# The shared expert's gate and up products with the weights stationary: inner units on partitions instead of tokens

## The chip, the cores and the metric

The kernel is one program on one core of a Trainium2 chip. The metric is the device time of a run in microseconds; the number given is the median of the runs. In the core, TensorE (PE in the profile, its weight loads PEld) does matrix products and transposes into PSUM; VectorE (DVE), ScalarE (ACT) and GpSimd (POOL) work on elements; SyncE (SP) issues most of the transfers. Each engine runs its own list of instructions in order, and they meet by semaphores: an instruction that waits holds up all that stand behind it on its engine.

## The reference

A graph network of two attention layers over 1250 nodes with 768 features is followed by a mixture of experts with one shared expert that every token passes. All of it is float32. The part that the change touches, for x of 1250 x 768:

```
xt = layernorm(x)                                   # 1250 x 768
scores = softmax(xt @ gate_w + gate_b)              # 16 experts, 4 of them chosen
...
sh = silu(xt @ sWu + sbu) * (xt @ sWg + sbg)        # 1250 x 512, the shared expert
y = y + sh @ sWd + sbd                              # back to 768
```

sWu and sWg are 768 x 512 ("up" and "gate"), sWd is 512 x 768 ("down"). The routed experts compute the same form for the tokens that chose them.

## The kernel before

Tokens are cut into NT = 10 tiles of 128. The 768 features are KC = 6 chunks of 128, the 512 inner units KH = 4 chunks of 128. The program goes through stages, each a block with one list for each engine and a meeting of all engines at its end: sorting of the edges, the two graph layers (projection, edge logits, softmax, aggregation), the head, the routed experts, and the copy to the output.

The head (class Head, L1541 and on) does three things at once. First, it finishes the second graph layer for each tile: activation, three normalisations (whose square sums ScalarE makes, whose roots GpSimd works out, and whose scaling VectorE and ScalarE do), and the transposed tile xT for the products (`turn` on TensorE, `take_x` on ScalarE). Second, it makes the router's logits (`logits`, L1720 to L1729) and, once all ten tiles have theirs, the routing tables on VectorE (`tables`, a generator whose pieces are taken one for each step). The last pieces are one-hot matrices for two tiles each (`onehots`, L2151 to L2154), which TensorE sums (`sum_pairs`, L1796) into `pairs` (L2161), the list of tokens for the routed experts. Third, it runs the shared expert: for each tile i the gate product, the up product and the down product.

The order is written out by hand. Every engine runs the same loop over steps p = 0 to 29. Tile i = p // 3 has its gate in step 3i, its up in step 3i + 1; in step 3i + 2 come the multiplication for tile i and the down product of tile i - 1. Up to step FRONT = 17 each step also holds one half of the normalising work for a later tile; after it VectorE takes one piece of the tables ahead of its part for the shared expert. The chosen experts are counted by TensorE in step 22 (COUNT_AT), the pairs are summed in steps 28 to 32 (PAIRS_AT). The weights of the pairs are made ahead of the counts.

Before the change the tokens lie on partitions. In `product` a chunk of xT (128 features x 128 tokens) is the stationary operand and 512 columns of the weights move past it, six times:

```
for c in range(KC):
    last = pe.matmul(ps[:, :], self.xT[:, i, c, :], K.W[:, 0, at + c * HID:at + (c + 1) * HID], ...
```

As the biases of 512 units then run along the row, each is loaded into all partitions (256 KB) and added by VectorE (`add_gate_bias` L1975, `add_up_bias` L1980, both 128x512). ScalarE does the silu (L1884), VectorE the multiplication (L1988). The down product needs the inner units on partitions, so TensorE turns the activation with four transposes (`turn_act` L1770), and ScalarE copies them to SBUF (`take_act` L1891). The down product (L1781) follows, and VectorE adds it and the down bias to the token rows (`add_y` L1993, L1995). psG, psU, psA and the bank of the router's logits are one PSUM bank each, psX and psY two.

The shared expert's weights and biases are loaded by SyncE in the softmax stage of the second layer (`shared_weights`, L1526). SyncE writes the finished rows to memory (L1656) and, once the tables are made, loads the first routed expert. At the end of the head GpSimd gathers the first tokens by `pairs` (L1706). The routed experts' stage then loads the second expert (L2250, L2254) and starts its products (L2380).

## Time and profile before

| | us |
|---|---|
| median of 3 runs | 2806.38 (2802.47 to 2807.67) |
| the profiled execution | 2805.93 |
| its span, first to last instruction | 2804.2 |
| TensorE busy | 2434.8 (87%) |
| weight loads busy | 1348.1 (48%) |
| VectorE busy | 1820.5 (65%) |
| ScalarE busy | 1266.8 (45%) |
| GpSimd busy | 986.8 (35%) |
| length of the head | about 254 (1732.3 to 1986.4) |

All rows here come from that one profiled execution, and their starts are microseconds from the beginning of its span. An instruction's duration can overlap the start of the next one on its engine, since the engines are pipelined; start to start is what it costs in a row of its kind. A float32 product appears as two records of matmul and two of weight load. Idle time that stands in brackets is that just before the instruction, with what ended it. In names, expert_weights is the large buffer K.W in which, besides the weights, the head's working tiles lie; pen and pen_first are buffers of earlier stages that the activation reuses, and head_psL is the bank of the logits, the counts and the pairs.

### The profile page before, as it was taken

Reading aid. Unit: us, or ns where it says so; the run is one execution under the profiler, and the core shown is the slowest. Engines: PE = TensorE matmul, PEld = TensorE weight load, DVE = VectorE, ACT = ScalarE, POOL = GpSimd, SP = SyncE. Lnnn points to the kernel's source line nnn. Section 1 sums busy time; section 2 is a strip of 40 time slices with the busy share of each in tenths; the row PEclk is TensorE's granted clock in tenths of the full one; section 3 lists DMA queues with packets and bytes.
Section 4 is the critical chain, followed back from the end, with each engine's and each line's share of the span. In section 5 each row is a group of like instructions: output and inputs, shape, how many; then the busy total and the mean of one; then the engine's idle time right before and its main releaser. Section 6 shows DMA issues by size and latency. Waiting matters only on the chain. (4 is left out here: it accounts for less than half of the span.)

```text
span 2804.2 us, 49511 instructions
## 1 busy us (share of the span) xinstructions
PE 2434.8 (87%) x8580; PEld 1348.1 (48%) x8581; DVE 1820.5 (65%) x7091; ACT 1266.8 (45%) x4233; POOL 986.8 (35%) x1273
## 2 busy tenths in 40 slices
PE   4997999839992798999948996798799999999995
PEld 2554555425551464555524553454455555555552
DVE  5887999959998555999977997758322222222221
ACT  1006999928885002999947886630000000000000
POOL 0104666537771101666627775310011111111110
PEclk9999999969996899999978998898899999999997
DMA  4006888738883002888857886211642462244223
GB/s 151 21 29 208 267 267 264 222 108 306 304 301 103 29 29 101 263 266 262 264 164 270 305 306 203 68 61 52 229 138 46 135 206 45 45 133 129 45 45 78
DMA packets 136852, 453.28 MB, mean 162 GB/s; under 512 B 19825, under 2 KB 43794, under 8 KB 136702
## 3 DMA queue, kind: packets, MB, share of 16 engines
q0 software_dynamic: 69664, 328.90, 37.5%
q1 hardware_dynamic: 67122, 123.66, 13.5%
q8 instruction: 22, 0.36, 0.1%
q14 instruction: 44, 0.36, 0.0%
HBM read 418.18 MB, written 38.30 MB: 163 GB/s over the span
## 5 line engine op out<-in xcount | busy, mean ns | idle before, releaser
L949 POOL DMA_INDIRECT lg_hse<-hs_table,src_columns x368 | 353.4, 960 | 447.7 <-POOLq L806 304.0
L1047 PE MATMUL lg_ps<-hd_parts,lg_ohT 128*128 x2208 | 439.0, 329 | 50.8 <-ACT lg_ohT L1095 27.1
L1147 DVE CUSTOM_DVE_ANT_0 lg_tt<-lg_tt,lg_arow 128x96 f32<-128x96 f32 x2208 | 408.9, 247 | 0.0
L1047 PEld LDWEIGHTS lg_ps<-hd_parts,lg_ohT 128*128 128x128 bf16 x2208 | 209.0, 97 | 309.3 <-issue 190.4
L2459 ACT ACTIVATE h<-h 128x512 f32<-128x512 f32 x46 | 28.9, 629 | 705.1 <-DVE h L2494 705.1
L1051 PE MATMUL lg_ps<-lg_hse,ident 128*128 128x388 f32 x736 | 301.2, 491 | 0.0
L2380 PE MATMUL routed_psG<-expert_weights,h 128*128 x552 | 250.1, 603 | 11.2 <-issue 11.2
L1312 PE MATMUL ag_ps<-ag_msg,ag_oh 128*128 128x388 f32 x736 | 242.9, 493 | 11.9 <-ACT ag_msg L1327 11.9
L1312 PE MATMUL ag_ps<-expert_weights 128*128 128x388 f32 x736 | 242.8, 493 | 11.7 <-ACT expert_weights L1327 11.7
L2415 PE MATMUL routed_psY<-expert_weights,h 128*128 x736 | 246.6, 489 | 2.5 <-DVE h L2508 2.5
L2380 PE MATMUL routed_psU<-expert_weights,h 128*128 x552 | 244.5, 592 | 0.0
L1327 ACT ACTIVATE expert_weights<-expert_weights,logits 128x96 f32<-128x96 f32 x736 | 205.4, 361 | 48.4 <-DMA expert_weights<-hs_table,src_columns 45.0
L1327 ACT ACTIVATE ag_msg<-ag_hse,logits 128x96 f32<-128x96 f32 x736 | 205.0, 361 | 49.0 <-DMA ag_hse<-hs_table,src_columns 42.0
L949 POOL DMA_INDIRECT ag_hse<-hs_table,src_columns x184 | 183.4, 997 | 86.1 <-issue 55.5
L949 POOL DMA_INDIRECT expert_weights<-hs_table,src_columns x184 | 183.0, 995 | 86.2 <-issue 55.8
L2324 POOL COPY routed_iy<-pairs 128x1 int32 (+1 forms) x46 | 8.3, 181 | 566.9 <-DVE h L2516 566.9
L1077 ACT ACTIVATE lg_tt<-lg_tt 128x96 f32<-128x96 f32 x736 | 196.8, 276 | 0.8 <-DVE lg_tt L1144 0.8
L1312 PEld LDWEIGHTS ag_ps<-ag_msg,ag_oh 128*128 128x128 f32 x736 | 141.1, 192 | 113.4 <-issue 15.0
L1312 PEld LDWEIGHTS ag_ps<-expert_weights 128*128 128x128 f32 x736 | 141.1, 192 | 113.2 <-issue 14.6
L1133 DVE TENSOR_TENSOR lg_tt<-lg_ps,lg_hse 128x776 f32<-128x776 f32 x184 | 175.6, 954 | 19.5 <-PE lg_ps L1047 19.5
L2415 PEld LDWEIGHTS routed_psY<-expert_weights,h 128*128 128x128 f32 x736 | 137.1, 191 | 89.3 <-issue 4.6
L2516 DVE SCALAR_TENSOR_TENSOR h<-expert_weights,pairs,routed_psY 128x768 f32<-128x768 f32 x46 | 46.6, 1013 | 198.3 <-issue 99.3
(404 smaller groups left out, 3967.8 us busy)
## 6 DMA issues: line engine op xcount, KB each, us to landing
lg_dstrow<-sorted_dst SPq DMA_DIRECT2D x184, 128.0 KB, 4.9
expert_weights<-in_L_ffn_Wu_dram SPq DMA_DIRECT2D x9, 1536.0 KB
expert_weights<-in_L_ffn_Wg_dram SPq DMA_DIRECT2D x9, 1536.0 KB
expert_weights<-in_L_ffn_Wd_dram SPq DMA_DIRECT2D x9, 1536.0 KB
hs_table<-proj_row SPq DMA_DIRECT2D x20, 388.0 KB, 2.3
lg_hse<-hs_table,src_columns POOLq DMA_INDIRECT x368, 5.2
Wd<-in_L_gnn_Wdst_dram SPq DMA_DIRECT2D x2, 2304.0 KB, 8.8
Ws<-in_L_gnn_Wsrc_dram SPq DMA_DIRECT2D x2, 2304.0 KB, 14.2
```

Source lines behind the costliest of these rows:

```text
L949: self.pool.indirect_dma_start(self.hse[:, k, j, :], None, self.K.hs_tab, bass.IndirectOffsetOnAxis(ap=self.K.srccol[:, 2 * n + j:2 * n + ...
L1047: last = pe.matmul(ps[q][j][:, a, 0:HW], ohT[:, k % ONEHOT_SLOTS, j * P:(j + 1) * P], K.hdp[:, bass.ds(b, 1), part_, a * HW:(a + 1) * HW], ...
L1051: last = pe.matmul(ps[q][j][:, a, 0:HW], K.ident[:, :], hse[:, k, j, a * HW:(a + 1) * HW], start=False, stop=True)
L1077: last = act.activation(half, half, ACT.Copy, accum_out=part[:, k, H + h:H + h + 1])
L1133: dve.tensor_tensor(tt[:, k, 0, :, :], ps[k % 2][0][:, :, 0:HW], hse[:, k, 0, :].rearrange("p (a n) -> p a n", a=2), ALU.add).then_inc(sum ...
L1147: last = dve.tensor_tensor_reduce(out=t4[:, x // HH, cols], in0=t4[:, x // HH, cols], in1=arow[:, x // HH % 2, cols], scale=1.0, scalar=0. ...
L1312: last = pe.matmul(ps[k][:, a, 0:HW], oh[:, k, j, :], msg[:, k, j, a * HW:(a + 1) * HW], start=(j == 0), stop=(j == 1))
L1327: last = act.activation(msg[:, k, 1, at:at + HD], hse[:, k, 1, at:at + HD], ACT.Copy, scale=K.lg[:, bass.ds(n, 1), H + h:H + h + 1].rearra ...
L2380: last = pe.matmul(ps[:, :], xT[:, k, c, :], W[:, bass.ds(s, 1), at + c * HID:at + (c + 1) * HID], start=(c == 0), stop=(c == KC - 1))
L2415: last = pe.matmul(psY[:, a, 0:HALF], aT[:, k, c, :], W[:, bass.ds(s, 1), cols:cols + HALF], start=(c == 0), stop=(c == KH - 1))
L2459: act.activation(su[:, k, :], su[:, k, :], ACT.Silu).then_inc(silu_made, 1)
L2516: dve.scalar_tensor_tensor(out=y[:, k, :].rearrange("p (a n) -> p a n", a=2), in0=bias(slot_of(n), 2 * HID, DM).rearrange("p (a n) -> p a ...
```

## The change

The two products are turned around. A block of 128 x 128 of the weights is now stationary and the 128 tokens of xT move, so that the result has the inner units on partitions and the tokens along the row, as the down product wants it. A product has 24 such blocks instead of six matmuls. The biases are loaded as columns, four elements on each partition. ScalarE takes the up product from PSUM with its bias and the silu in one go, in four instructions of 128 columns. VectorE does gate bias and multiplication in one scalar_tensor_tensor, again in four instructions, and writes the stationary operand of the down product. The two bias additions, the transposes of the activation, their bank and ScalarE's copy of them are gone. The gate bank and the activation aT now have two buffers each.

```diff
--- before.py
+++ after.py
@@ -1518,6 +1518,7 @@
 SLOT = WD + KH * DM + BW
 TAIL = 816
 BR = WD + KH * DM
+COLUMNS = (("bu", 0), ("bg", HID))
 MATRICES = (("Wu", WU, KC, HID), ("Wg", WG, KC, HID), ("Wd", WD, KH, DM))
 
 SURE = (N * TOPE + P - 1) // P // 2
@@ -1528,7 +1529,10 @@
     for dram, at, n, w in MATRICES:
         sp.dma_start(K.W[:, 0, at:at + n * w].rearrange("p (k n) -> p k n", n=w),
                      A["L0_ffn_s" + dram].rearrange("(k p) n -> p k n", p=P)).then_inc(K.shared_in, 16)
-    for name, at, w in BIASES:
+    for name, at in COLUMNS:
+        sp.dma_start(K.W[:, 0, BR + at:BR + at + KH], A["L0_ffn_s" + name].rearrange("(c p) -> p c", p=P),
+                     allow_slow_non_contiguous=True).then_inc(K.shared_in, 16)
+    for name, at, w in BIASES[2:]:
         sp.dma_start(K.W[:, 0, BR + at:BR + at + w], bcast(A["L0_ffn_s" + name], P)).then_inc(K.shared_in, 16)
 
 
@@ -1559,10 +1563,10 @@
         self.xn_out = [sem(f"xn_out{k}") for k in range(2)]
         (self.x_used, self.xn_made, self.turned, self.xT_made, self.logits_made) = (
             sem(n) for n in ("x_used", "xn_made", "turned", "xT_made", "logits_made"))
-        (self.gate_made, self.up_made, self.gated, self.biased, self.silu_made, self.act_made, self.act_turned,
-         self.actT_made, self.y_made, self.y_taken, self.rows_done, self.acc_in) = (
-            sem(n) for n in ("gate_made", "up_made", "gated", "biased", "silu_made", "act_made", "act_turned",
-                             "actT_made", "y_made", "y_taken", "rows_done", "acc_in"))
+        (self.gate_made, self.up_made, self.silu_made, self.actT_made, self.y_made, self.y_taken, self.rows_done,
+         self.acc_in) = (
+            sem(n) for n in ("gate_made", "up_made", "silu_made", "actT_made", "y_made", "y_taken", "rows_done",
+                             "acc_in"))
         (self.iotas, self.exp_ready, self.scores_made, self.chosen, self.counted, self.tables_made, self.onehots_made,
          self.pairs_summed, self.pairs_made) = (
             sem(n) for n in ("iotas", "exp_ready", "scores_made", "chosen", "counted", "tables_made", "onehots_made",
@@ -1578,8 +1582,8 @@
         self.acc4 = K.acc.rearrange("p t (a n) -> p t a n", a=2)
         self.xT = K.acc[:, :, 0:DM].rearrange("p t (k n) -> p t k n", n=P)
         pen = Arena(K.pen[:, :])
-        self.su, self.gg, self.aa = (pen.take([P, HID]) for _ in range(3))
-        self.aT = Arena(K.pen_first[:, :, :].rearrange("p c l -> p (c l)")).take([P, KH, P])
+        self.su = pen.take([P, HID])
+        self.aT = pen.take([P, 2, KH, P])
         route = Arena(K.lg[:, :, :].rearrange("p g x -> p (g x)"))
         self.gw = route.take([P, KC, NE])
         self.rows = route.take([P, 2, NE])
@@ -1610,8 +1614,8 @@
         self.place, self.lane = (sb(n, [P, TOPE, NT], I32) for n in ("place", "lane"))
         self.psX = ctx.enter_context(nc.psum_tensor("head_psX", [P, 2, 512], F32))
         self.psY = ctx.enter_context(nc.psum_tensor("head_psY", [P, 2, 512], F32))
-        self.psG, self.psU, self.psA, bank = (
-            ctx.enter_context(nc.psum_tensor(f"head_ps{n}", [P, 512], F32)) for n in ("G", "U", "A", "L"))
+        self.psG = ctx.enter_context(nc.psum_tensor("head_psG", [P, 2, 512], F32))
+        self.psU, bank = (ctx.enter_context(nc.psum_tensor(f"head_ps{n}", [P, 512], F32)) for n in ("U", "L"))
         self.psL = bank[:, 0:NT * NE]
         self.psC = [bank[:, (i + 1) * NT * NE:(i + 2) * NT * NE] for i in range(2)]
         self.psP = bank[:, 0:2 * TM]
@@ -1741,34 +1745,27 @@
                 logits(s - 4)
 
         def product(ps, at, i):
-            for c in range(KC):
-                last = pe.matmul(ps[:, :], self.xT[:, i, c, :], K.W[:, 0, at + c * HID:at + (c + 1) * HID],
-                                 start=(c == 0), stop=(c == KC - 1))
+            for c in range(KH):
+                for j in range(KC):
+                    cols = at + j * HID + c * P
+                    last = pe.matmul(ps[:, c * P:(c + 1) * P], K.W[:, 0, cols:cols + P], self.xT[:, i, j, :],
+                                     start=(j == 0), stop=(j == KC - 1))
             return last
 
         def gate(i):
             pe.wait_ge(self.xT_made, i + 1)
             if i == 0:
                 pe.wait_ge(K.shared_in, LOADS)
-            else:
-
-                pe.wait_ge(self.gated, i)
-            product(self.psG, WG, i).then_inc(self.gate_made, 1)
+            if i >= 2:
+
+                pe.wait_ge(self.actT_made, i - 1)
+            product(self.psG[:, i % 2, :], WG, i).then_inc(self.gate_made, 1)
 
         def up(i):
             if i > 0:
 
-                pe.wait_ge(self.biased, i)
+                pe.wait_ge(self.silu_made, i)
             product(self.psU, WU, i).then_inc(self.up_made, 1)
-
-        def turn_act(i):
-            pe.wait_ge(self.act_made, i + 1)
-            if i > 0:
-
-                pe.wait_ge(self.actT_made, i)
-            for c in range(KH):
-                last = pe.transpose(self.psA[:, c * P:(c + 1) * P], self.aa[:, c * P:(c + 1) * P], K.ident[:, :])
-            last.then_inc(self.act_turned, 1)
 
         def down(i):
             pe.wait_ge(self.actT_made, i + 1)
@@ -1778,7 +1775,7 @@
             for a in range(2):
                 for c in range(KH):
                     cols = WD + c * DM + a * HALF
-                    last = pe.matmul(self.psY[:, a, 0:HALF], self.aT[:, c, :], K.W[:, 0, cols:cols + HALF],
+                    last = pe.matmul(self.psY[:, a, 0:HALF], self.aT[:, i % 2, c, :], K.W[:, 0, cols:cols + HALF],
                                      start=(c == 0), stop=(c == KH - 1))
             last.then_inc(self.y_made, 1)
 
@@ -1810,8 +1807,6 @@
             i = p // 3
             if p % 3 == 0:
                 gate(i)
-                if i > 0:
-                    turn_act(i - 1)
             elif p % 3 == 1:
                 up(i)
             elif i > 0:
@@ -1820,7 +1815,6 @@
                 half_behind((2 * LEAD + p) // 2, (2 * LEAD + p) % 2)
             if p == COUNT_AT:
                 count()
-        turn_act(NT - 1)
         down(NT - 1)
         for p in range(3 * NT, PAIRS_AT[-1] + 1):
             sum_pairs_beside(p)
@@ -1880,16 +1874,16 @@
                            ACT.Copy).then_inc(self.xT_made, 1)
 
         def silu(i):
-            act.wait_ge(self.biased, i + 1)
-            act.activation(self.su[:, :], self.su[:, :], ACT.Silu).then_inc(self.silu_made, 1)
-
-        def take_act(i):
-            act.wait_ge(self.act_turned, i + 1)
-            if i > 0:
-
-                act.wait_ge(self.y_made, i)
-            act.activation(self.aT[:, :, :].rearrange("p c n -> p (c n)"), self.psA[:, :], ACT.Copy)\
-               .then_inc(self.actT_made, 1)
+            act.wait_ge(self.up_made, i + 1)
+            if i == 0:
+                act.wait_ge(K.shared_in, LOADS)
+            else:
+
+                act.wait_ge(self.actT_made, i)
+            for c in range(KH):
+                cols = slice(c * P, (c + 1) * P)
+                last = act.activation(self.su[:, cols], self.psU[:, cols], ACT.Silu, bias=K.W[:, 0, BR + c:BR + c + 1])
+            last.then_inc(self.silu_made, 1)
 
         def scores():
             act.wait_ge(self.exp_ready, 1)
@@ -1902,12 +1896,8 @@
                 half((2 * LEAD + p) // 2, (2 * LEAD + p) % 2)
             if p == SCORES_AT:
                 scores()
-            i = p // 3
-            if p % 3 == 0 and i > 0:
-                take_act(i - 1)
-            elif p % 3 == 1:
-                silu(i)
-        take_act(NT - 1)
+            if p % 3 == 1:
+                silu(p // 3)
 
     def dve(self, dve):
         K = self.K
@@ -1968,24 +1958,21 @@
             if 0 <= s - 1 < NT:
                 layer_norm(s - 1)
 
-        def add_gate_bias(i):
+        def multiply(i):
             dve.wait_ge(self.gate_made, i + 1)
+            dve.wait_ge(self.silu_made, i + 1)
             if i == 0:
                 dve.wait_ge(K.shared_in, LOADS)
-            dve.tensor_tensor(self.gg[:, :], self.psG[:, :], K.W[:, 0, BR + HID:BR + 2 * HID], ALU.add)\
-               .then_inc(self.gated, 1)
-
-        def add_up_bias(i):
-            dve.wait_ge(self.up_made, i + 1)
-            dve.tensor_tensor(self.su[:, :], self.psU[:, :], K.W[:, 0, BR:BR + HID], ALU.add).then_inc(self.biased, 1)
-
-        def multiply(i):
-            dve.wait_ge(self.gated, i + 1)
-            dve.wait_ge(self.silu_made, i + 1)
-            if i > 0:
-
-                dve.wait_ge(self.act_turned, i)
-            dve.tensor_tensor(self.aa[:, :], self.gg[:, :], self.su[:, :], ALU.mult).then_inc(self.act_made, 1)
+            if i >= 2:
+
+                dve.wait_ge(self.y_made, i - 1)
+            for c in range(KH):
+                cols = slice(c * P, (c + 1) * P)
+                at = BR + HID + c
+                last = dve.scalar_tensor_tensor(out=self.aT[:, i % 2, c, :], in0=self.psG[:, i % 2, cols],
+                                                scalar=K.W[:, 0, at:at + 1], in1=self.su[:, cols], op0=ALU.add,
+                                                op1=ALU.mult)
+            last.then_inc(self.actT_made, 1)
 
         def add_y(i):
             rows = K.h[:, i, :].rearrange("p (a n) -> p a n", a=2)
@@ -2009,11 +1996,7 @@
             elif p > FRONT:
                 next(tables, None)
             i = p // 3
-            if p % 3 == 0:
-                add_gate_bias(i)
-            elif p % 3 == 1:
-                add_up_bias(i)
-            else:
+            if p % 3 == 2:
                 multiply(i)
                 if i > 0:
                     add_y(i - 1)
```

## Rows read from the trace of the kernel before

**Rows 1.** Windows: length, busy by engine with instructions, granted clock, DMA share and rate.

```profile
1785.80:1882.90 97.10, 97.10 (x366) 56.27 (x365) 63.52 (x106) 51.93 (x76) 23.80 (x82) 0.98 0.19 64
1882.90:1986.40 103.50, 86.13 (x282) 48.78 (x281) 84.71 (x214) 7.12 (x11) 1.32 (x2) 0.92 0.20 74
```

**Rows 2.** Order of time, VectorE, tables: start, us, what [idle before <- releaser].

```profile
1883.74 0.32 DVE L2053 TENSOR_TENSOR logits<-head_psL,logits 128x160 f32<-128x160 f32 x1
...
1888.37 0.69 DVE L1975 TENSOR_TENSOR pen<-head_psG,expert_weights 128x512 f32<-128x512 f32 x1 [3.60 <-PE head_psG L1745]
1888.98 0.31 DVE L2059 TENSOR_REDUCE logits<-expert_weights 128x10 f32<-128x160 f32 x1
...
1956.05 0.69 DVE L1975 TENSOR_TENSOR pen<-head_psG,expert_weights 128x512 f32<-128x512 f32 x1
...
1964.32 0.69 DVE L1980 TENSOR_TENSOR pen<-head_psU,expert_weights 128x512 f32<-128x512 f32 x1 [3.75 <-PE head_psU L1745]
...
1983.91 0.28 DVE L2161 TENSOR_SCALAR pairs<-head_psL,iota_part 128x54 int32<-128x54 f32 x1 [1.29 <-PE head_psL L1796]
```

**Rows 3.** Chain that ended last, behind the head's end: start, us, what.

```profile
2002.94 11.22 DMA expert_weights<-in_L_ffn_bd_dram
...
2015.17 8.49 PE routed_psG L2380 x12
```

**Rows 4.** Order of time, TensorE, first part of the head, same columns as rows 2.

```profile
1784.46 1.51 PE L1727 MATMUL head_psL<-logits,expert_weights 128*128 128x16 f32 x12 [2.69 <-ACT expert_weights L1879]
1785.82 7.09 PE L1745 MATMUL head_psG<-expert_weights 128*128 128x512 f32 x12
1792.75 0.60 PE L1770 MATMUL head_psA<-ident,pen 128*128 128x128 f32 x4
1793.18 0.82 PE L1718 MATMUL head_psX<-ident,expert_weights 128*128 128x128 f32 x6
1793.84 5.32 PE L1745 MATMUL head_psU<-expert_weights 128*128 128x512 f32 x12
1798.99 1.41 PE L1727 MATMUL head_psL<-logits,expert_weights 128*128 128x16 f32 x12
1800.25 5.41 PE L1781 MATMUL head_psY<-expert_weights,pen_first 128*128 128x384 f32 x16
```

**Rows 5.** Order of time, TensorE, end of the head.

```profile
1929.12 0.66 PE L1770 MATMUL head_psA<-ident,pen 128*128 128x128 f32 x4 [1.42 <-DVE pen L1988]
...
1957.95 6.33 PE L1745 MATMUL head_psU<-expert_weights 128*128 128x512 f32 x12
1964.12 1.93 PE L1796 MATMUL head_psL<-expert_weights,head_lane_oh 128*128 128x108 f32 x16
...
1972.36 5.42 PE L1781 MATMUL head_psY<-expert_weights,pen_first 128*128 128x384 f32 x16 [0.70 <-ACT pen_first L1891]
1977.62 4.61 PE L1796 MATMUL head_psL<-expert_weights,head_lane_oh 128*128 128x108 f32 x40
```

**Rows 6.** Order of time, ScalarE, first shared tile.

```profile
1783.61 0.79 ACT L1879 ACTIVATE expert_weights<-head_psX 128x768 f32<-128x768 f32 x1
```

**Rows 7.** Order of time, VectorE, first shared tile, same columns.

```profile
1774.66 0.69 DVE L1975 TENSOR_TENSOR pen<-head_psG,expert_weights 128x512 f32<-128x512 f32 x1 [3.48 <-PE head_psG L1745]
```

**Rows 8.** Groups by shape, ScalarE, same columns.

```profile
L1896 ACT ACTIVATE expert_weights<-logits 128x160 f32<-128x160 f32 x1 | 0.3, 336 | 6.0 <-DVE logits L2056 6.0
```

**Rows 9.** Groups by shape, VectorE, same columns.

```profile
L1343 DVE TENSOR_SCALAR ag_oh<-iota_free,dst_in_block 128x128 f32<-128x128 f32 x184 | 43.9, 280 | 1.0 <-DVEq L1336 1.0
...
L1993 DVE TENSOR_TENSOR h<-h,head_psY 128x768 f32<-128x768 f32 x10 | 9.5, 950 | 11.8 <-PE head_psY L1781 11.7
...
L2092 DVE SCALAR_TENSOR_TENSOR expert_weights<-expert_weights 128x160 f32<-128x160 f32 x4 | 1.3, 324 | 0.1
```

**Rows 10.** DMA issues: what, queue, count, KB each, us to landing.

```profile
logits<-in_L_ffn_gate_w_dram SPq DMA_DIRECT2D x1, 48.0 KB, 6.4
```

**Rows 11.** Groups by shape, TensorE weight loads: busy us, mean ns, idle.

```profile
L1727 PEld LDWEIGHTS head_psL<-logits,expert_weights 128*128 128x128 f32 x120 | 14.7, 192 | 5.6 <-ACT expert_weights L1879 2.9 <-issue 1.9
```

## The prediction

> **What bounds the kernel now.** I read the page first, then the windows of the stage that the diff touches, then that stage in order of time on TensorE, VectorE and ScalarE, last the chain from the stage's end on. The page shows the kernel bound by TensorE on average, but the change lies in one stage, the head, and the head has two parts. In the 97.1 us from 1785.8 to 1882.9 TensorE is busy in all of them, VectorE for 63.5 and ScalarE for 51.9; in the next 103.5 us TensorE drops to 86.1 and VectorE rises to 84.7 [rows 1]. So up to the last token tile's router logits TensorE is the bound. From the table on VectorE (its first instruction at 1883.74) the routing tables on VectorE set the time, because the shared expert's additions stand in the same queue and make the tables wait: 3.60 us for the gate product of tile 6, 3.75 us for the up product of tile 9 [rows 2]. The head ends when the pairs are made (1983.91, rows 2). Behind it the weights of the second expert are loaded, the last piece for 11.22 us, before the dense stretch of the routed experts begins at 2015.17 [rows 3]. None of that work is started by anything but the end of the head, and what follows is TensorE without gaps. I therefore pass a shift of the head's end on to the end of the kernel one for one.
>
> **The products on TensorE.** A product of 128 tokens was six blocks with 512 moving columns, in f32 two records each: 12 records, 5.15 us from its start to the next one's (1793.84 to 1798.99, rows 4). Now it is 24 blocks with 128 moving columns, 48 records. No weight block of f32 with 128 moving columns stands in the trace, so I bound a record from its neighbours: twelve router records with 16 moving columns take 1.26 us (1798.99 to 1800.25), 0.105 each; six transposes with 128 moving columns take 0.66 (1793.18 to 1793.84), 0.110 each [rows 4]; sixteen records of the pair sums, which also load 128x128 of f32 for each and move 108 columns, take 1.76 (1.93 less the 0.17 by which a group's last record outlasts the next group's start, 5.32 against 5.15 in rows 4), 0.110 each [rows 5]; the forty at 1977.62 average 0.115, with waits inside [rows 5]. Take 0.1095: 48 x 0.1095 = 5.26, so +0.10 a product, with ends at -0.11 (0.105) and +0.37 (0.115). The four transposes of the activation go, 0.43 a tile (1792.75 to 1793.18, rows 4). Ahead of the last router logits stand the products of tiles 0 to 5 and the transposes of tiles 0 to 4: 12 x 0.10 = +1.2 and 5 x 0.43 = -2.2, together **-1.0 us** (-3.5 to +2.2 between the ends).
>
> **The first tile.** TensorE waits once in this part, 2.69 us at 1784.46 for ScalarE's copy of the second token tile (1783.61), which stands behind the first silu [rows 4, 6]. The gate bias addition held VectorE for 3.48 us at 1774.66 [rows 7]. Without it, what VectorE does for ScalarE comes earlier by something between 0.6 (the addition alone) and 4.1; ScalarE then meets the silu sooner, but the silu is now four instructions. Of 128 columns one lasts at most the 0.336 of a 160-column one [rows 8]; VectorE's and ScalarE's ends overlap the next start by 0.08, so four take about 1.1, where one took about 0.55. I take **-1.0** for this stall (-2.7, the whole of it, to +0.5). After the 2.69 us the gate product ran 7.09 instead of 5.32: the granted clock had fallen to its lower level for a part of it [rows 4]. After an idle of 1.42 us at 1929.12 the transposes ran 0.66, hardly longer than the 0.60 elsewhere [rows 4, 5]. The new idle (1.7) is nearer to the second; I take **-1.0** of the 1.8 (0 to -1.8). The tables start 3.0 us earlier.
>
> **The tables on VectorE.** The wait for the gate product of tile 6 goes with its addition: the tables continue at 1885.2 (the exponentials are 0.34 behind the row that hands them over, one instruction of 0.336 [rows 8]) instead of 1888.98: **-3.8** [rows 2]. It was the slack in which the tables ran behind the products; the multiplication of tile 6, now in its own place three steps on, finds its product done long before. Six further bias additions stand between there and the end of the first two one-hot tiles (up of 6, gate and up of 7 and 8, gate of 9), each 0.61 to the next start (1888.37 to 1888.98, rows 2; the last of the six is 1956.05): **-3.7**. Three multiplications grow from 0.61 to four of 128 columns. One of these with a scalar per partition is bounded by 0.280 below and the 160-column 0.324 above [rows 9]; less 0.08 of overlap and plus some 0.03 for reading PSUM, four take 1.1 (0.8 to 1.4): **+1.5** (+0.6 to +2.4). The sum to this point is -3.0 - 3.8 - 3.7 + 1.5 = -9.0: the step that ended at 1956.05 ends at 1947.1.
>
> **The tail.** From here TensorE orders the work: up of tile 9 began 1.9 us after that step (1957.95), and now at 1949.0; it takes 6.17 (1957.95 to 1964.12, partly at the low clock [rows 5]) plus 0.1, and I add 0.9 because TensorE will have been idle longer ahead of it (the row with the full loss is the 7.09 in rows 4): 1956.2. The sums over two one-hot tiles (1.76) and the down product of tile 8, 5.2, end at 1963.1. VectorE adds the result (0.950 [rows 9], 1.1 until TensorE has seen it), the second down product starts at 1964.2 and ends 5.26 later (1972.36 to 1977.62, rows 5) at 1969.5; the old last stretch from there to the pairs was 6.3 (1977.62 to 1983.91) and stays: 1975.8. So the 3.75 us wait on tile 9 does go, but the addition of tile 8's result, for which VectorE now comes too early, waits in its place for about 5, and the transposes and the copy of tile 9 (with 0.70 of wait) leave the path. **The head ends 8.1 us earlier**, 1983.9 to 1975.8.
>
> **Moved and added elsewhere.** Two bias loads become loads of single elements, 512 each. They are issued in the softmax stage, over 300 us before the first use; the nearest row, a load in 64-byte runs, lands in 6.4 us [rows 10]. Ten times that would still be hidden, and nothing else waits in SyncE's queue in that block; I take 0, 0 to +2 if the block's end waits for the issue. The new waits are up of a tile for the silu of the tile before, gate for the multiplication two tiles back, silu for the multiplication of the tile before, and the multiplication for the down product two tiles back. Each names work that ends at least one product, 5 us, before the waiter is reached. Behind up and gate the down product is queued, and VectorE's addition waits for that; behind silu stands ScalarE's copy of a token tile, for which TensorE's router logits wait, as before. ScalarE loses ten copies and gains thirty instructions; at 51.9 of 97.1 it has room.
>
> The profiled execution took 2805.93 us, 0.45 below the median of 2806.38, so 2806.4 - 8.1 = **2798.3**.
>
> **Rivals.**
> *Weight loads in the way (slower).* A load of 128x128 f32 is busy for 0.192 us [rows 11]. In the old product it hid behind a record of 0.43; now it does not fit behind one of 0.11. If load and record took turns, a record would cost 0.192 + 0.110 = 0.30 and a product 14.5, +9.3: +112 for twelve in the bound part, and 8 x 9.3 less some 14 us of idle (103.5 less 86.1 in rows 1, not all usable) +60 behind: about 2970. It decides from 0.123 a record on, where the eight microseconds are eaten (0.77 x 12 = 9 us). Against it: the router records load the same block every 0.105 us although each load lasts 0.192, so loads overlap each other and the records; for it, only that no row has 128 columns moving beside it. 5 in 100. The Trainium skill (TensorE: Matmul & The Clock Gate, section Part 3, The mechanism) says that a weight load overlaps matmuls in flight only where its row group differs; here it never does, and by the page's 107 ns for a load (section LDWEIGHTS) the estimate would be 0.22 a pair and a kernel near 2890. By that rule, a pair-sum record of 108 columns would take some 0.2, and the trace shows 0.110, so it disagrees.
>
> *VectorE's gain turns into waits (no change).* The multiplication and the addition of the result are the only places left where VectorE meets TensorE. If the front is held by the loop of squares, roots and normalisation instead (VectorE 63.5 busy but chained), or the tail by the two down products, as my own working half says, then only the tables' -3.8 and little else stays: some -3, 2803.4. For it: the tail wait above. Against: TensorE has no idle in the front. 22 in 100.
>
> *A slower front (slightly slower).* Records at 0.13 instead of 0.11, from the supply of four times as many instructions or from the clock in stretches of short records: +1.0 a product, +12 in front less 8: 2810. The forty records in rows 5 with 0.115 set its likelihood: 7 in 100.
>
> **Numbers.** The ends of the terms are -2.5 and +3.2 around the products, -1.7 and +1.5 around the stall, -0.8 and +1.0 around the clock, 0.9 each way around the multiplications, -0.9 for the last up product, +2 for the loads; they don't all fall one way, and I take some 5 us to either side for the forecast, 2793 to 2803, with 66 in 100. Faster by over 0.2% (5.6 us, about what a measurement of this kernel can tell) 0.66; within 0.2% 0.22; slower 0.12. The range, 2792 to 2806, holds the forecast and the second rival.
>
> **What would show it.** The product's start-to-start near 5.26 us and 48 records; no idle over 2 us ahead of the second gate product and its length; tables' first row near 1880.7; no wait ahead of the row behind the exponentials; a wait of 4 to 5 us at the addition of tile 8's result; pairs at 1975.8. Records over 0.123, or tables that start later than 1883, would make it wrong.

## The result, and the profile after

The changed kernel takes 2800.31 us (median; 2798.12 to 2802.03), the kernel before, timed beside it, 2805.36 us (2802.32 to 2809.13). The ratio is 0.9983 [0.9976, 0.9990]: 5.05 us less, where 8.1 were forecast. The gain is real, since the interval lies below one, but it falls just short of the 0.2% that the prediction had named as its bound. Timed again later (experiment 8) it was 5.78 us, ratio 0.998 [0.9971, 0.9989]. The profiled execution took 2799.86 us with a span of 2798.1, against 2804.2 before.

The head starts at 1763.84 in the profile before and at 1762.51 in the one after, and anywhere from 1762.0 to 1765.7 in the other profiles of this study, whatever the kernel. So positions that are called *relative* count from there, the head's first transposes, and 1.33 of the 6.1 us between the two spans lie ahead of the head.

Two windows of the kernel after, in the columns of [rows 1]: the first part of the head up to the tables, and from there to the pairs.

```profile
1784.50:1880.30 95.80, 95.80 (x697) 85.10 (x696) 58.03 (x110) 50.15 (x85) 18.79 (x77) 0.98 0.19 66
1880.30:1978.00 97.70, 82.21 (x550) 70.35 (x549) 81.22 (x218) 6.19 (x18) 1.03 (x1) 0.93 0.21 79
```

TensorE is still busy without a gap in the first part, now with 697 records of matmul where there were 366, and the weight loads have gone from 56 to 85 us of it. VectorE has lost 5.5 us there. The bounds are the same as before.

TensorE of the kernel after in order of time, first tiles and tail (columns as [rows 4]):

```profile
1782.00 1.51 PE L1731 MATMUL head_psL<-logits,expert_weights 128*128 128x16 f32 x12 [1.29 <-ACT expert_weights L1873]
1783.36 7.23 PE L1751 MATMUL head_psG<-expert_weights 128*128 128x128 f32 x48
1790.43 0.82 PE L1722 MATMUL head_psX<-ident,expert_weights 128*128 128x128 f32 x6
1791.09 5.52 PE L1751 MATMUL head_psU<-expert_weights 128*128 128x128 f32 x48
1796.45 1.41 PE L1731 MATMUL head_psL<-logits,expert_weights 128*128 128x16 f32 x12
...
1946.15 4.03 PE L1793 MATMUL head_psL<-expert_weights,head_lane_oh 128*128 128x108 f32 x16 [11.13 <-DVEq L2138]
1949.97 6.39 PE L1751 MATMUL head_psU<-expert_weights 128*128 128x128 f32 x48
1956.19 1.93 PE L1793 MATMUL head_psL<-expert_weights,head_lane_oh 128*128 128x108 f32 x16
1957.96 5.34 PE L1778 MATMUL head_psY<-expert_weights,pen 128*128 128x384 f32 x16
1964.44 5.40 PE L1778 MATMUL head_psY<-expert_weights,pen 128*128 128x384 f32 x16 [1.14 <-DVE h L1980]
```

Against [rows 4]: the stall ahead of the second logits is 1.29 instead of 2.69, the second gate product (1783.36) is as long as before, and a product at full clock takes 5.36 from its start to the next one's (1791.09 to 1796.45), 0.1117 for each of 48 records. Against [rows 5]: the up product of tile 9 still starts only behind the first sums, for which TensorE has stood idle for 11.13 us.

VectorE of the same kernel, the tables' beginning and the tail:

```profile
1881.12 0.32 DVE L2036 TENSOR_TENSOR logits<-head_psL,logits 128x160 f32<-128x160 f32 x1
...
1882.55 0.32 DVE L2042 TENSOR_REDUCE logits<-expert_weights 128x10 f32<-128x160 f32 x1 [0.40 <-ACT expert_weights L1890]
...
1941.20 1.13 DVE L1972 SCALAR_TENSOR_TENSOR pen<-head_psG,expert_weights,pen 128x128 f32<-128x128 f32 x4 [0.15 <-DVE run_before L2188]
1942.25 0.94 DVE L1980 TENSOR_TENSOR h<-h,head_psY 128x768 f32<-128x768 f32 x1
...
1957.62 1.13 DVE L1972 SCALAR_TENSOR_TENSOR pen<-head_psG,expert_weights,pen 128x128 f32<-128x128 f32 x4 [1.67 <-ACT pen L1885]
1963.34 0.95 DVE L1980 TENSOR_TENSOR h<-h,head_psY 128x768 f32<-128x768 f32 x1 [4.59 <-PE head_psY L1778]
...
1975.98 0.27 DVE L2144 TENSOR_SCALAR pairs<-head_psL,iota_part 128x54 int32<-128x54 f32 x1 [1.29 <-PE head_psL L1793]
```

The waits of 3.60 and 3.75 in [rows 2] are gone. The row behind the exponentials (1882.55) waits only 0.40, for ScalarE. A wait of 4.59 for the down product of tile 8 has come (1963.34), with 1.67 ahead of it. The multiplication costs 1.04 to the next start (1941.20 to 1942.25).

| relative, us | before | after | difference | forecast |
|---|---|---|---|---|
| second gate product starts | 21.98 | 20.85 | -1.13 | -1.0 |
| tables' first row | 119.90 | 118.61 | -1.29 | -3.0 |
| row behind the exponentials | 125.14 | 120.04 | -5.10 | -6.8 |
| first two one-hot tiles made | 192.21 | 185.56 | -6.65 | -9.0 |
| pairs | 220.07 | 213.47 | -6.60 | -8.1 |
| routed experts' first transposes | 228.17 | 221.69 | -6.48 | -8.1 |
| from there to the end of the span | 812.19 | 813.90 | +1.71 | 0 |

The last line has one place. At the kernel's last change of expert two products follow short idles. TensorE of the kernel before, columns as in [rows 4]:

```profile
2750.12 5.41 PE L2380 MATMUL routed_psG<-expert_weights,h 128*128 x12 [3.12 <-issue]
2769.26 6.92 PE L2415 MATMUL routed_psY<-expert_weights,h 128*128 x16 [2.54 <-DVE h L2508]
```

TensorE of the kernel after, the same two:

```profile
2742.46 7.11 PE L2363 MATMUL routed_psG<-expert_weights,h 128*128 x12 [3.40 <-issue]
2763.30 7.12 PE L2398 MATMUL routed_psY<-expert_weights,h 128*128 x16 [2.54 <-DVE h L2491]
```

The gate product there took 5.41 before and 7.11 after; the other one took 0.20 more. That is the +1.71 but for 0.19, and it is the clock: both products have the work that takes 5.3 to 5.4 elsewhere.

### The profile page after: what moved, and what is told of

It is laid out like the page before. It is cut to its first block and busy times, and to the rows that moved or that the text cites. A ratio compares the mean times of both kernels' runs of the same rounds, so it can differ in the third digit from the quotient of the medians.

```text
span 2798.1 us, 50887 instructions
## 1 busy us (share of the span) xinstructions
PE 2432.1 (87%) x9260; PEld 1407.7 (50%) x9261; DVE 1812.6 (65%) x7101; ACT 1265.5 (45%) x4253; POOL 983.0 (35%) x1273
## 5 line engine op out<-in xcount | busy, mean ns | idle before, releaser
L2363 PEld LDWEIGHTS routed_psG<-expert_weights,h 128*128 128x128 f32 x552 | 107.1, 195 | 138.7 <-issue 127.3
```

Of the source, the lines that this page charges most:

```text
L2363: last = pe.matmul(ps[:, :], xT[:, k, c, :], W[:, bass.ds(s, 1), at + c * HID:at + (c + 1) * HID], start=(c == 0), stop=(c == KC - 1))
```

## The experiments

Theory, from these two profiles: the head's end sets the time; of its shift of 6.6 us about half is the place of VectorE's waits and half the work that VectorE no longer does; the new product is close to neutral; and the tail is now held by TensorE's order. Rivals: the change in the front (products, stall) makes the gain (it has 1.29 of the 6.6); the shift is lost again behind the head. All times of pairs below are relative, each from one profile of its kernel.

**1. The wait alone, in the kernel before.** The gate bias is added two steps later, just ahead of the multiplication.

```diff
-            if p % 3 == 0:
-                add_gate_bias(i)
-            elif p % 3 == 1:
+            if p % 3 == 1:
                 add_up_bias(i)
-            else:
+            elif p % 3 == 2:
+                add_gate_bias(i)
                 multiply(i)
```

> The kernel before, with one edit: VectorE adds the gate bias of a tile in the step of its multiplication, not in the step of the gate product. Products, transposes and copies stay. Theory (the largest part of the gain is the 3.6 us for which the tables stood behind the gate bias of tile 6): the row behind the exponentials starts about 3.8 us earlier, then the up bias of tile 6 is met 0.9 us too early (up product of tile 6 ends at 1893.8, tables' piece at 1892.9) and waits; pairs come 2.8 us earlier, about 2802.6. Rival (the gain came from fewer instructions on VectorE and TensorE, not from the place of the wait): no change beyond 1 us, since the number of instructions is the same.

Measured: 2804.49 us, ratio 0.9992 [0.9983, 1.0001], where 2802.6 was expected; pairs 219.57, 0.50 earlier than before, as the rival had it. The row behind the exponentials comes 4.27 earlier, so the wait of 3.60 did go, and it came back. TensorE of this kernel, the gate products of tiles 7, 8 and 9:

```profile
1900.53 7.08 PE L1745 MATMUL head_psG<-expert_weights 128*128 128x512 f32 x12 [2.10 <-DVE pen L1975]
...
1926.07 8.31 PE L1745 MATMUL head_psG<-expert_weights 128*128 128x512 f32 x12 [7.17 <-DVE pen L1975]
...
1949.22 6.99 PE L1745 MATMUL head_psG<-expert_weights 128*128 128x512 f32 x12 [4.08 <-DVE pen L1975]
```

And VectorE, its new waits, at the up bias of tiles 6 and 8:

```profile
1893.37 0.69 DVE L1980 TENSOR_TENSOR pen<-head_psU,expert_weights 128x512 f32<-128x512 f32 x1 [1.12 <-PE head_psU L1745]
...
1940.09 0.69 DVE L1980 TENSOR_TENSOR pen<-head_psU,expert_weights 128x512 f32<-128x512 f32 x1 [1.89 <-PE head_psU L1745]
```

For the up product of tile 6 VectorE is now too early. Ahead of the gate product of tile 8 TensorE, with one bank for it, waits 7.17 for VectorE and then runs partly at the lower clock, so the up product of tile 8 is late too. These two waits (3.01), and 0.61 for the gate addition of tile 6 that now stands behind the exponentials, are 3.62 of the 4.0 us that are lost again up to the one-hot tiles. The wait at the up bias of tile 9 (4.14) is hardly longer than before (3.75). A wait that is moved while the engines still meet a step later is not removed.

**2. The change with its waits put back.** VectorE waits for the gate and the up product in the old steps, without doing anything there.

```diff
             i = p // 3
+            if p % 3 == 0:
+                dve.wait_ge(self.gate_made, i + 1)
+            elif p % 3 == 1:
+                dve.wait_ge(self.up_made, i + 1)
             if p % 3 == 2:
```

> The changed kernel, with two waits put back on VectorE at the places where the bias additions stood: for the gate product in a tile's first step, for the up product in its second. No instruction of work is added. Theory (place of the waits): the tables stop again behind the gate product of tile 6, and pairs come about 2.5 to 4 us later than in the changed kernel: 2803 to 2804; the first tile's stall is again about 2.7 us long instead of 1.3. Rival (the gain is the removed instructions): unchanged from the changed kernel within 1 us, 2800.

Measured: 2803.64 us, ratio 0.9990 [0.9981, 1.0000]; pairs 217.11. VectorE of this kernel:

```profile
1886.95 0.32 DVE L2046 TENSOR_REDUCE logits<-expert_weights 128x10 f32<-128x160 f32 x1 [3.80 <-PE head_psG L1751]
...
1960.20 0.39 DVE L2138 TENSOR_TENSOR expert_weights<-head_tilef,expert_weights 128x216 f32<-128x216 f32 x1 [3.67 <-PE head_psU L1751]
```

Both old waits are back with their old size, and 3.64 of the 6.60 us at the pairs are gone. So the place of the waits is worth 3.6 us there and everything else 3.0. The 3.6 come from the gate products: the tables start 0.84 later (the first tile's stall is 2.40 again) and wait 3.40 longer for tile 6, while from the one-hot tiles to the pairs 0.7 come back. The wait for the up product of tile 9 (3.67) costs nothing, since it only takes the place of other waits. The times alone could not carry this split: the ratios of this kernel and of the change, 0.9990 and 0.9983, are about 2 us apart and their intervals overlap.

**3. One gate bank.** The change, but all gate products share one bank, so each waits for the multiplication of the tile before.

```diff
-            if i >= 2:
-                pe.wait_ge(self.actT_made, i - 1)
-            product(self.psG[:, i % 2, :], WG, i)...
+            if i >= 1:
+                pe.wait_ge(self.actT_made, i)
+            product(self.psG[:, 0, :], WG, i)...
```

> The changed kernel with one gate bank instead of two: a gate product waits for the multiplication of the tile before, not of two tiles before. Theory (the first experiment gave its 3.8 us back because its single gate bank held TensorE for 2.1, 7.2 and 4.1 us ahead of the gate products of tiles 7 to 9): the gate products of tiles 7, 8 and 9 wait for the multiplications of 6, 7 and 8, which stand between pieces of the tables; up of tile 8 ends then near the multiplication of tile 8, the up of tile 9 comes behind the sums as before, so TensorE idles by 15 us but the pairs come only 0 to 3 us later. Rival (the second bank is worth nothing, the place of the wait alone gives the gain): the pairs come at the same time as in the changed kernel, within 0.3 us.

Measured: 2800.17 us, ratio 0.9972 [0.9960, 0.9984] (the kernel before, timed beside it, 2808.1); pairs 213.72, 0.25 later than with two banks. TensorE of this kernel, gate products of tiles 7 to 9 and up product of tile 9:

```profile
1901.27 5.60 PE L1751 MATMUL head_psG<-expert_weights 128*128 128x128 f32 x48 [0.88 <-DVE pen L1972]
...
1925.97 7.93 PE L1751 MATMUL head_psG<-expert_weights 128*128 128x128 f32 x48 [8.04 <-DVE pen L1972]
...
1946.44 5.60 PE L1751 MATMUL head_psG<-expert_weights 128*128 128x128 f32 x48 [2.01 <-DVE pen L1972]
1953.64 5.54 PE L1751 MATMUL head_psU<-expert_weights 128*128 128x128 f32 x48
```

TensorE is held as in experiment 1 (8.04 us ahead of tile 8), yet VectorE is not: from the tables' first row to the first one-hot tiles it takes 66.96 us, 66.94 with two banks. It now meets TensorE in one place for each tile, at the tile's end, where the up product has been made too. The 0.25 is a sum of two parts that nearly cancel. The tables start 1.37 later: the second logits start at 19.5 as with two banks, but take 2.58 to the next start instead of 1.36, and nothing there waited for a bank. From the one-hot tiles to the pairs 1.14 come back, 0.84 of it because the last up product, now shortly behind the late gate product, runs at full clock. So the second bank was worth nothing here. What experiment 1 lacked is, by its waits, the removal of the second meeting place, the up bias; no run moves both waits in the kernel before, so that is read from the traces and not tested by itself.

**4. More work for VectorE.** One extra 128x512 addition for each of tiles 0 to 5, or for each of tiles 6 to 9.

```diff
+            if i < 6:       # the other kernel: i >= 6
+                dve.tensor_tensor(self.extra, K.ones[:, 0:1].broadcast_to([P, HID]), K.W[:, 0, 0:HID], ALU.add)
             last.then_inc(self.actT_made, 1)
```

> The changed kernel with one addition of 128x512 more on VectorE behind the multiplication of each of the tiles 0 to 5 (six times, 0.61 us each, to a buffer that nothing reads). Theory (TensorE bounds that part, VectorE has waits of up to 8.8 us there): tables and pairs come at the same time from the head's first transposes on, within 0.3 us. Rival (the removed additions paid there too): up to 6 x 0.61 = 3.7 us later.

Measured: 2799.01 us (one run); tables 118.60, pairs 213.38. Six additions in the front cost nothing.

> The changed kernel with the same addition behind the multiplications of tiles 6 to 9 (four times 0.61 us). Theory (VectorE orders the time from the tables to the first one-hot tiles): the additions of 6, 7 and 8 count in full, 1.8 us at the first one-hot tile and in the pairs; that of tile 9 falls into VectorE's wait for the down product. Rival (waits swallow it, as the equal tail on TensorE does): under 0.5 us in the pairs.

Measured: 2800.99 us (one run); the first one-hot tiles 1.86 later, as three additions of 0.61 make; pairs only 0.94 later. TensorE of this kernel in the tail:

```profile
1948.84 3.92 PE L1794 MATMUL head_psL<-expert_weights,head_lane_oh 128*128 128x108 f32 x16 [12.39 <-DVEq L2141]
1952.60 5.54 PE L1752 MATMUL head_psU<-expert_weights 128*128 128x128 f32 x48
```

An addition that VectorE does behind the tables' start counts one for one up to the one-hot tiles. Then the up product of tile 9 took 5.54 instead of 6.39, after a longer idle: half of the cost was won back by the clock, and no rule for when is seen in these runs. That the additions ahead of the tables had been free explains why only those behind it were a gain.

**5. Fewer moving columns.** The change, but in four of the six feature chunks of each gate and up product only 64 of the 128 tokens move, so the products are incomplete for half of the tokens.

```diff
+                    n = P if j in (0, KC - 1) else P // 2
-                    last = pe.matmul(ps[:, c * P:(c + 1) * P], K.W[:, 0, cols:cols + P], self.xT[:, i, j, :],
+                    last = pe.matmul(ps[:, c * P:c * P + n], K.W[:, 0, cols:cols + P], self.xT[:, i, j, 0:n],
```

> The changed kernel, but four of the six feature chunks of each gate and up product move only the first 64 of the 128 token columns (the other 64 miss those chunks' share, so the result is another one). Weight loads, records and their order stay. Of a product's 48 records 32 move 64 columns. Theory (a record costs what its weight load costs, 0.11 us): the product stays at 5.36 us. Rival (a record costs what its moving columns cost): 16 x 0.1117 + 32 x 0.056 = 3.6 us a product, and the first part of the head 17 us shorter.

Measured: 2822.71 us (one run), 14.6 more than the kernel before beside it, and so about 20 more than the change, from which it differs; its pairs (233.51) come 20.0 later. TensorE of this kernel:

```profile
1767.69 10.61 PE L1752 MATMUL head_psG<-expert_weights 128*128 128x128 f32 x48 [0.90 <-ACT expert_weights L1874]
1778.09 2.58 PE L1731 MATMUL head_psL<-logits,expert_weights 128*128 128x16 f32 x12
1780.51 10.59 PE L1752 MATMUL head_psU<-expert_weights 128*128 128x128 f32 x48
...
1795.86 10.59 PE L1752 MATMUL head_psG<-expert_weights 128*128 128x128 f32 x48
...
1821.07 5.52 PE L1752 MATMUL head_psG<-expert_weights 128*128 128x128 f32 x48
1826.43 1.41 PE L1731 MATMUL head_psL<-logits,expert_weights 128*128 128x16 f32 x12
```

At full clock the product takes 5.36 (1821.07 to 1826.43), to the hundredth what it takes with all columns. So the 0.1117 of a record is not paid for its columns; what stays the same is one weight block of 128x128 for each. (A fixed cost of the record itself would look the same; no run changes the block alone.) And the first three products took 10.4 each: in the windows of this kernel the granted clock is 0.50, the lower level (1.2 GHz), from 1767.7 to 1806.2, and 1.00 in the later one.

```profile
1767.70:1806.20 38.50, 37.60 (x174) 37.20 (x175) 24.06 (x46) 17.46 (x29) 10.07 (x33) 0.50 0.22 72
1821.10:1840.20 19.10, 19.10 (x144) 16.98 (x143) 14.59 (x29) 15.49 (x23) 3.36 (x11) 1.00 0.14 42
```

TensorE was busy for 37.6 of those 38.5 us. With full columns its first product took 8.25 and the next was at full clock. The up product of tile 9 took 10.3 here as well, against 6.22 in the change. The products in between, with as few columns, ran at full clock.

**6. The last products ahead of the sums.** The first sums stand behind up 9 and down 8 in TensorE's list, the next two ahead of the last down product; nothing else is changed. Once in the changed kernel, once in the kernel before.

```diff
-            sum_pairs_beside(p)
             i = p // 3
...
             if p == COUNT_AT:
                 count()
+            sum_pairs_beside(p)
+        sum_pairs_beside(3 * NT)
         down(NT - 1)
-        for p in range(3 * NT, PAIRS_AT[-1] + 1):
+        for p in range(3 * NT + 1, PAIRS_AT[-1] + 1):
```

> The changed kernel, with another order on TensorE at the end of the head: in steps 28 and 29 the up product of tile 9 and the down product of tile 8 go ahead of the sums over one-hot tiles, and the sums of tiles 4 and 5 go ahead of the last down product. Theory (the tail is ordered by TensorE: it idles 11.13 us ahead of the first sum and then does up, down, down while VectorE waits 1.67 + 4.59 + 1.62 us): those waits of VectorE go, pairs come 7 to 8 us earlier, about 2792.5 (ratio to the kernel before 0.995 or a little better). Rival (VectorE's own work sets the tail): no more than 1 us against the changed kernel, near 2799.5.

> The kernel before, with the same new order on TensorE at the end of the head. There TensorE idles 5.13 us ahead of the transposes of tile 8 and 2.65 us ahead of the sums, and VectorE waits 3.75, 1.59 and 1.64 us. Theory (tail ordered by TensorE in both kernels, and what the change brings stands ahead of it): about 7 us less than the kernel before, 2798.4; the difference to the changed kernel with the same order stays 5 to 7 us. Rival (the new order is worth something only where the transposes are gone, since they chain TensorE to VectorE's multiplication): 2 us or less.

Measured: in the changed kernel 2792.37 us (2790.84 to 2795.85), ratio 0.9947 [0.9934, 0.9961], pairs 207.77; in the kernel before 2802.25, ratio 0.9983 [0.9974, 0.9992], pairs 215.95, 4.12 earlier. The changed kernel with the new order, repeated in experiment 8, on TensorE:

```profile
1934.97 5.52 PE L1751 MATMUL head_psU<-expert_weights 128*128 128x128 f32 x48
1946.29 4.03 PE L1793 MATMUL head_psL<-expert_weights,head_lane_oh 128*128 128x108 f32 x16 [5.80 <-DVEq L2139]
```

and on VectorE, all its waits between the tables' first row and the pairs:

```profile
1882.66 0.32 DVE L2043 TENSOR_REDUCE logits<-expert_weights 128x10 f32<-128x160 f32 x1 [0.40 <-ACT expert_weights L1891]
...
1941.35 1.12 DVE L1973 SCALAR_TENSOR_TENSOR pen<-head_psG,expert_weights,pen 128x128 f32<-128x128 f32 x4 [0.15 <-DVE run_before L2189]
...
1968.33 0.27 DVE L2145 TENSOR_SCALAR pairs<-head_psL,iota_part 128x54 int32<-128x54 f32 x1 [1.29 <-PE head_psL L1793]
```

Up 9 (1934.97) runs in what was idle time; the waits of 1.67, 4.59 and 1.62 are gone, and up to the last sums VectorE alone bounds the tail. In the kernel before the same order helps less, 4.12 where 7 had been expected, for up 9 stays behind the transposes of tile 8's activation, which wait for a multiplication among the tables, and runs 6.75 us with a part in low clock. In that profile the tables also began 1.05 later than before, since the second gate product took 8.22 instead of 7.09 and the logits ahead of it 2.06 instead of 1.51.

**7. Two attempts to go on from there.** The front's lead raised from 4 to 5 token tiles (`LEAD = 5`, with the first logits and transposes moved ahead of the first product on TensorE), on top of experiment 6:

> The changed kernel with the products ahead of the sums at the end (as in the second experiment) and one size changed: the products begin one normalising step later (LEAD 5 instead of 4), so that two product steps move from the first part of the head, where TensorE is full, into the part of the tables, where it idled 5.8 us. Theory (first part bound by TensorE, second by VectorE): the first part loses a step of 12.5 us with products and gains one without, of 10.6; about 2 us less than the second experiment, 2790.5. Rival (the chain of squares, roots and normalisation is as long as TensorE's work in the first part): no gain, and since TensorE has now less idle in the second part, up to 5 us more, 2797.

Measured: 2800.52 us, ratio 0.9971 [0.9962, 0.9980], more than the theory (2790.5) and the rival (2797) had; pairs 211.62, 3.85 later than in the profile of experiment 6, the last down product 12.6 later. TensorE of this kernel:

```profile
1775.86 1.54 PE L1722 MATMUL head_psX<-ident,expert_weights 128*128 128x128 f32 x6 [5.62 <-ACT expert_weights L1871]
...
1952.88 6.05 PE L1751 MATMUL head_psG<-expert_weights 128*128 128x128 f32 x48
...
1960.54 5.54 PE L1751 MATMUL head_psU<-expert_weights 128*128 128x128 f32 x48
```

The tables start no earlier: at 118.70, where the same order without the lead has 120.23 here and 118.62 in its repeat (experiment 8). With two product steps fewer in the front TensorE waits there for ScalarE's work on the token tiles instead (5.62 at 1775.86), so in this run that work takes the front as long as the products do. And the shared products that were put off stand behind the first sums, where TensorE is the tail's bound.

And TensorE kept busy with 20 products of the identity with itself ahead of the head's first transposes and 8 ahead of the second logits, again on top of experiment 6:

> The changed kernel with the products ahead of the sums at the end, and with matmuls of the identity into unused banks: twenty ahead of the first transposes of the head, eight ahead of the second tile's logits, where TensorE idled. Theory (two places run at the lower clock level: the first gate product, 8.25 instead of 5.36 us, and the second, 7.1 to 8.3): both run at the full level; the first is partly given back, since the second tile's copy on ScalarE comes later than TensorE; together 2 to 4 us less than the second experiment, 2789. Rival (the first part is held there by ScalarE and VectorE): nothing, or the filler's own 1 to 2 us more.

Measured: 2795.11 us (2792.57 to 2795.15), ratio 0.9955 [0.9941, 0.9969]; pairs 205.05. TensorE of this kernel:

```profile
1763.92 8.58 PE L1751 MATMUL head_psG<-expert_weights 128*128 128x128 f32 x48 [0.90 <-ACT expert_weights L1880]
...
1779.69 1.95 PE L1812 MATMUL head_psY<-ident 128*128 128x128 f32 x16
1781.64 1.51 PE L1731 MATMUL head_psL<-logits,expert_weights 128*128 128x16 f32 x12
1783.00 5.60 PE L1751 MATMUL head_psG<-expert_weights 128*128 128x128 f32 x48
```

The second gate product takes 5.60, at full clock for once, so the lost 1.7 in it are indeed the clock of a TensorE that had been idle. The twenty products ahead of the first transposes did nothing of the kind: the first gate product (1763.92) took 8.58, in the change 8.41. The tables start at 116.99, 1.63 earlier than in the repeat of experiment 6, but the pairs only 0.67, for in the tail the down product of tile 8 takes 6.69 instead of 5.64. The whole kernel is not faster than in experiment 6. In its profile it took 815.23 from the routed experts' first transposes to the end, and that execution, 2792.57, is the fastest of the five; what the others lose is not seen.

**8. Both versions again, side by side on one chip, in five rounds.**

> The changed kernel itself, timed again beside the next one on one chip. Theory (the shift of the head's end passes to the kernel's end one for one, and the rest of the program varies by about 2 us in granted clock): ratio 0.9975 to 0.999, pairs within 1 us of 213.5 us behind the head's first transposes, the stall ahead of the second logits 1.3 to 2.0 and the second gate product 7 to 8.5. Rival (the first measurement was low because something behind the head is slower with this change): ratio again 0.998 or above with the time from the routed experts' first transposes to the end over 813.5, where the kernel before has 812.

> The changed kernel with the up product of tile 9 and the down product of tile 8 ahead of the sums, timed again beside the changed kernel on one chip. Theory (one for one): pairs 207.8 behind the head's first transposes, 5.7 before the changed kernel's, and the median 4 to 7 us below it, so a ratio near 0.996. Rival (its first ratio of 0.9947 shows that the order brings more than the head's shift): 9 to 11 us below the changed kernel, ratio near 0.9945.

Measured, with 2806.34 us before: the change 2800.56 (2799.14 to 2803.14), ratio 0.998 [0.9971, 0.9989], pairs 213.52; with the new order 2791.82 (2789.36 to 2794.03), ratio 0.9948 [0.9934, 0.9962], pairs 205.72. The order is worth 7.80 at the pairs and 8.74 in the medians. In the first profile of this version the second gate product had taken 8.46 instead of 7.23 and started 0.39 later, so its tables began 1.61 later: most of what lies between its 5.70 and the 7.80 here. The one-for-one passage holds between these two within a microsecond; neither of the two figures that I had written down (4 to 7, 9 to 11) was met.

Between the kernel before and the change it holds less well: 6.60 at the pairs, 5.05 and 5.78 in the medians. The rest of the program took 813.9 and 814.1 in the change's two profiles and 812.2, 810.9 and 814.1 in the three with the old product. The two products at the last change of expert account for these: they took 5.41 and 6.92 before, 5.41 and 5.42 in experiment 1 (the 810.9), 7.11 and 7.12 in the old kernel of experiment 6 and in both profiles of the change. In the nine profiles of the variants of the change the first of the two took 7.08 to 7.11 as well, and the second 6.92 to 7.12. So the gate product there ran partly at the lower clock in all eleven profiles with the new product and in one of three with the old one. That points at the change, but three are too few to say so, and what would do it is open.

## Why the prediction was right or wrong

The time was forecast as 2798.3 and came at 2800.31, inside the range and inside the 2793 to 2803 around the forecast. The direction and the place of the gain were right, its size was 3 us too large; the time is only 2.0 off because the kernel before, timed beside it, was 1.0 lower than in the three runs from which the forecast started. Step by step:

**What bounds the kernel**: right. The front is free for VectorE (experiment 4, six additions for nothing), the tables are not (three additions, 1.86). But the front has a second bound close behind TensorE, the work on the token tiles: with two product steps taken out the tables began no earlier (experiment 7).

**The products**: this term was mis-sized. A record of 128 columns takes 0.1117, not 0.1095, a product 5.36, +0.21 and not +0.10. Together with the transposes, 12 x 0.21 - 5 x 0.43 = +0.4 in place of -1.0. The value lies inside the ends (0.105 to 0.115), but I had taken one just below both of the nearest rows, which read 0.110, with the forty sums at 0.115 on the other side. The rival of serial loads is refuted: 24 blocks in two records each take 5.36 us while one load lasts about 0.195. The Trainium skill's rule (TensorE: Matmul & The Clock Gate, section Part 3, The mechanism), that a weight load overlaps matmuls in flight only with another row group, does not hold for this product: the estimate by it was 0.22 a pair, and the trace shows 0.1117. The same section also lets a load run ahead where it goes to the background weight buffer, which the trace would fit. By the page's rule for a load, its columns over 1.2 (section LDWEIGHTS), the estimate for 128 columns is 107 ns, near the 0.1117, and experiment 5 fits a record whose load sets its price. So one load and its record do overlap here, and successive loads came no closer than that.

**The first tile**: the stall lost 1.4 (2.69 to 1.29), and the second gate product starts 1.13 earlier where -1.0 was forecast: right. **The clock of the second gate product failed**: 7.23 after, 7.09 before, no part of the 1.0 was won. I had let the transposes behind an idle of 1.42 stand for it; in the runs with all columns and a lead of 4 the product behind this stall took 6.96 to 8.46 after idles of 1.28 to 2.69, whatever their length, and 5.60 only where the idle was filled (experiment 7). This and the products make the tables start 1.29 earlier in place of 3.0.

**The wait for tile 6's gate product**: right, -3.8 forecast and -3.81 measured between the tables' first row and the one behind the exponentials.

**The bias additions**: one was counted twice. The sixth (1956.05 in [rows 2]) stands at the end of the stretch, not in it: five of them are -3.1, not -3.7. The multiplications were 1.04 against 0.61, +1.3 for three where +1.5 was taken. With both put right this step gives -1.8, forecast -2.2, measured -1.55. The bounds for a single small instruction did not hold, though their sums did: one multiplication of 128 columns lasts 0.344, above the 0.324 taken as its upper bound, and one silu 0.368, above 0.336, but four of either took 1.13 and 1.14, where 1.1 had been put. The 0.03 for reading PSUM in that sum comes from no row: the 128x512 addition that reads PSUM [rows 2] and the multiplication that doesn't (1949.62) both last 0.69 in the kernel before.

**The tail**: the mechanism was right. TensorE's order holds it, a wait stands at the addition of tile 8's result (4.59, forecast about 5), the transposes have left the path. The 0.9 for more low clock in up 9 were not lost (6.22 against 6.17 to the next start), so from the one-hot tiles to the pairs nothing was given back where 0.9 had been allowed. What I did not draw from my own picture is that this wait is TensorE's idle of 11.13 seen from the other side, and that two lines of order would take 7.8 us more.

**Passing the shift on one for one**: not met. -6.60 at the pairs became -5.05 and -5.78 in the medians. In the profiles +1.71 stands behind the head, in two products at the last change of expert that ran partly at the lower clock; a change of clock there was put at nothing.

**The rivals.** The result fell into the class of "VectorE's gain turns into waits", within 0.2%, but not by its mechanism. Waits did come in the tail, and the forecast had them priced. Beyond that the rival would have left only the moved wait of the tables; experiment 2, with the waits put back, still keeps 3.0 us. The slower front is refuted at 0.1117.

**Column loads at nothing**: right; the first gather of the aggregation stands 36.62 behind its block's start, 36.61 before. The page shows how they landed, 512 elements each:

```profile
expert_weights<-in_L_ffn_sbd_dram SPq DMA_DIRECT2D x1, 384.0 KB, 9.9
expert_weights<-in_L_ffn_sbu_dram SPq DMA_DIRECT2D x1, 2.0 KB, 14.0
```

14.0 us for 2 KB, where the 256 KB of the broadcast had taken 12.7, and with hundreds of microseconds in hand.

**Chances.** With -8.1 at the centre and two measurements at -5.05 and -5.78, 0.66 for "faster by over 0.2%" was too sure. The bound of 5.6 us stood only 2.5 short of the forecast, and of the terms that missed by half a microsecond or more, four (the record, the clock, the sixth addition, the passage to the end) missed towards less gain and only the 0.9 of up 9 the other way.

## What to carry to other kernels

Count the places where two engines meet, not only the instructions that go: here the moved waits gave 3.6 us at the pairs and everything else 3.0, the removed additions only where the engine was the bound; moving one wait while the engines still met a step later gave 0.5. When a stage ends with one engine waiting, look at the other engine's list for an item that waits ahead of work that is ready; here that order was worth more than the change itself. A float32 block of 128x128 with few moving columns was paid by the block and not by its columns, so 128 columns come at a record's price of 0.112 us where 512 had cost 0.43: turning a product round is close to neutral (+4%), and its worth lies in what it removes behind it.

## What the runs showed of the hardware

- A record with its own 128x128 float32 block takes 0.1117 us at full clock with 128 moving columns, the same with 64 in two thirds of the records (experiment 5), and 0.105 with 16; the 48 weight loads of a product, each recorded as 0.195 to 0.205 long, pass in the same 5.36 us.
- With half of the columns TensorE stayed at the lower level of its clock for three products in a row, though it was busy for 37.6 of 38.5 us, and in the one run the kernel became about 20 us slower than the change by doing less.
- What an engine wins ahead of an idle TensorE can be given back or doubled by the clock: +1.86 became +0.94 at the pairs in experiment 4, one gate bank's stalls won 1.14 back in experiment 3, and one product behind the last change of expert took 5.41 or 7.11.
